# First experts' output stored in slot order; the attention's first pass gathers two rows per token

### What does this kernel compute?

```python
# x [1, 4096, 256] f32; 8 experts, top 2, I = 256; 16 heads of 16
def ffn(h):                       # h = layernorm(x), no weights
    logits = h @ router_weight
    top_vals, top_idx = top_k(logits, 2)
    w = zeros(T, E).at[arange(T)[:, None], top_idx].set(softmax(top_vals))
    gu = einsum('th,ehf->tef', h, gate_up_proj) + gate_up_proj_bias
    gate, up = minimum(gu[..., ::2], 7), clip(gu[..., 1::2], -7, 7)
    act = (up + 1) * gate * sigmoid(1.702 * gate)
    return einsum('te,teh->th', w, einsum('tei,eih->teh', act, down_proj) + down_proj_bias)

def attn(h):
    q, k, v = h @ Wq + bq, h @ Wk + bk, h @ Wv + bv          # 16 heads of 16
    q, k = rope(q), rope(k)
    score = einsum('blhd,bmhd->bhlm', q, k) / sqrt(16)       # no softmax
    return einsum('bhlm,bmhd->blhd', score, v) @ Wo + bo

x = x + 0.5 * ffn(layernorm(x))
x = x + attn(layernorm(x))
x = x + 0.5 * ffn(layernorm(x))
```

### What was edited?

In the first experts, SyncE stores each tile's `ysb` by a plain transfer to `y_dram[0]` in slot order (71 x 128 rows) in place of GpSimd's scatter. In the attention's first pass GpSimd gathers, for each group of two 128-token tiles, the two rows of each token by four indirect transfers of 128 rows of 1 KB, with the slots of the tokens as indices (the routing's `rows` are copied into `sidx` as integers). A group's buffer is filled again once the group before last has been added, as before. GpSimd rotates no more: VectorE runs `rotate_whole` for all groups. ScalarE's high part of the q and k weights is taken inside the experts' loop's tail, not after it. The second experts and the last pass stay as they were. `rotate_whole` is among the functions printed above.

```diff
@@ -165,7 +165,7 @@
     with ctx:
 
         xn_dram = [scratch(f"xn_dram{n}", [T, H]) for n in range(2)]
-        y_dram = [scratch(f"y_dram{n}", [T * TOPK, H]) for n in range(2)]
+        y_dram = [scratch(f"y_dram{n}", [rows, H]) for n, rows in enumerate((FULL * P, T * TOPK))]
         q_dram = scratch("q_dram", [P, NT, H])
 
 
@@ -326,7 +326,7 @@
 
         L = [Layer(0), Layer(1)]
         A = Norm(2)
-        qk_ps, qk_sb, rot_parts, rot_done = sem("qk_ps"), sem("qk_sb"), sem("rot_parts"), sem("rot_done")
+        qk_ps, qk_sb, rot_done = sem("qk_ps"), sem("qk_sb"), sem("rot_done")
         rot_cos, g_used = sem("rot_cos"), sem("g_used")
         q_stored = [sem("q_stored_a"), sem("q_stored_b")]
         q_loaded = [sem(f"q_loaded_{j}") for j in range(4)]
@@ -338,7 +338,7 @@
         x_v = x.rearrange("b (p i) h -> p (b i) h", p=P)
         out_v = out.rearrange("b (p i) h -> p (b i) h", p=P)
         xn_v = [d.rearrange("(p i) h -> p i h", p=P) for d in xn_dram]
-        y_v = [d.rearrange("(p i k) h -> p i k h", p=P, k=TOPK) for d in y_dram]
+        y_v = y_dram[1].rearrange("(p i k) h -> p i k h", p=P, k=TOPK)
 
         def pair(v, g):
 
@@ -411,17 +411,14 @@
                     sp.wait_ge(L[n].scattered[k], 16 * sum(halves(s) for s in range(k, NP, RING)))
 
 
-            wait_scattered(0)
-            for b in range(2):
-                sp.dma_start(ybuf[:, b], pair(y_v[0], b)).then_inc(L[0].y_loaded[b], 16)
+            for t in range(NP):
+                for u in range(halves(t)):
+                    sp.wait_ge(L[0].y_sb, evicted(t, u))
+                    sp.dma_start(y_dram[0][(2 * t + u) * P:(2 * t + u + 1) * P, :],
+                                 ysb[:, t % RING, u, :]).then_inc(L[0].scattered[t % RING], 16)
             sp.wait_ge(qk_lo, 1)
             load_folded(wv, Wv, bv, out_w_loaded)
             sp.dma_start(wo, Wo.rearrange("(c p) o -> p c o", p=P)).then_inc(out_w_loaded, 16)
-            with sp.Fori(0, NG // 2 - 1) as it:
-                for b in range(2):
-                    g = it * 2 + b
-                    sp.wait_ge(L[0].y_used, g + 1)
-                    sp.dma_start(ybuf[:, b], pair(y_v[0], g + 2)).then_inc(L[0].y_loaded[b], 16)
 
 
             sp.wait_ge(L[0].y_used, NG)
@@ -441,12 +438,12 @@
 
             wait_scattered(1)
             for j in range(4):
-                sp.dma_start(ybuf[:, j], pair(y_v[1], j)).then_inc(L[1].y_loaded[j], 16)
+                sp.dma_start(ybuf[:, j], pair(y_v, j)).then_inc(L[1].y_loaded[j], 16)
 
             def finish(g, j, more):
                 sp.wait_ge(L[1].y_used, g + 1)
                 if more:
-                    sp.dma_start(ybuf[:, j], pair(y_v[1], g + 4)).then_inc(L[1].y_loaded[j], 16)
+                    sp.dma_start(ybuf[:, j], pair(y_v, g + 4)).then_inc(L[1].y_loaded[j], 16)
                 sp.dma_start(pair(out_v, g), pair(xs, g)).then_inc(out_stored, 16)
 
             with sp.Fori(0, NG // 4 - 1) as it:
@@ -525,27 +522,28 @@
                     if s + RING < NP:
                         pool.wait_ge(l.x_lo, turned(s))
                         gather(s + RING)
-                    if s >= 2:
+                    if n == 1 and s >= 2:
                         scatter(s - 2)
-                for s in range(NP - 2, NP):
-                    scatter(s)
+                if n == 1:
+                    for s in range(NP - 2, NP):
+                        scatter(s)
 
             experts(0)
             pool.wait_ge(qk_hi, 1)
             low(qk_w[1], qk_raw, qk_w[0]).then_inc(qk_lo, 1)
 
 
-            def first_pass(g, j, it):
-                if isinstance(g, int) and g >= NG - 2:
-                    return
-                v = qk[:, j % 2].rearrange("p u (h j c) -> p u h j c", j=HD // 2, c=2)
-                pool.wait_ge(rot_cos, g + 1)
-                pool.wait_ge(rot_parts, g + 1)
-                r, i = v[:, :, :, 0:ROT, 0], v[:, :, :, 0:ROT, 1]
-                nc.gpsimd.tensor_tensor(r, r, rotr, ALU.subtract)
-                nc.gpsimd.tensor_tensor(i, i, roti, ALU.add).then_inc(rot_done, 1)
-
-            stages(pool, first_pass)
+            for k in range(RING):
+                pool.wait_ge(L[0].scattered[k], 16 * sum(halves(t) for t in range(k, NP, RING)))
+            for g in range(NG):
+                b = g % 2
+                wait(pool, L[0].y_used, g - 1)
+                for u in range(2):
+                    for c in range(TOPK):
+                        at = (2 * g + u) * TOPK + c
+                        pool.indirect_dma_start(ybuf[:, b, u, c, :], None, y_dram[0],
+                                                bass.IndirectOffsetOnAxis(ap=sidx[:, at:at + 1], axis=0)
+                                                ).then_inc(L[0].y_loaded[b], 16)
 
             pool.wait_ge(mid_dve, 3)
             for b in range(2):
@@ -726,6 +724,9 @@
                 body(1)
                 with act.Fori(2, (NP - 1) // RING) as it:
                     body(it)
+                if l is L[0]:
+                    act.wait_ge(qk_folded, 1)
+                    nc.scalar.activation(qk_w[0][:, :, :], qk_raw, ACT.Copy).then_inc(qk_hi, 1)
                 for s in range((NP - 1) // RING * RING + 1, NP - 2):
                     step(s, (s - 1) % RING, (s - 1) // RING)
 
@@ -745,8 +746,6 @@
 
             gates(0)
             experts(L[0])
-            act.wait_ge(qk_folded, 1)
-            nc.scalar.activation(qk_w[0][:, :, :], qk_raw, ACT.Copy).then_inc(qk_hi, 1)
 
 
             def xT_high(g, b):
@@ -1389,6 +1388,7 @@
                 st.done(v.tensor_scalar(sign[:, :], second[:, :], -1.0, 0.5, ALU.mult, ALU.add))
                 st.done(v.tensor_scalar(second[:, :], second[:, :], 0.5, None, ALU.mult))
                 if n == 0:
+                    st.done(v.tensor_copy(sidx[:, 0:NQ], rows))
                     split_biases()
 
             def experts(l):
@@ -1467,7 +1467,7 @@
 
             def combine(l, g, j, k, between=None):
 
-                dve.wait_ge(l.y_loaded[j], 16 * (k + 1))
+                dve.wait_ge(l.y_loaded[j], (64 if l is L[0] else 16) * (k + 1))
 
                 def add(c):
                     return v.tensor_tensor(pair(xs, g), pair(xs, g), ybuf[:, j, :, c, :], ALU.add)
@@ -1485,16 +1485,6 @@
                 dve.wait_ge(A.x_hi, g + 1)
                 v.tensor_tensor(xT[1][:, b], ps[:, b, :].rearrange("p (u c t) -> p u c t", u=2, c=KC),
                                 xT[0][:, b].bitcast(F32), ALU.subtract).then_inc(A.x_lo, 1)
-
-            def rotate(g, b):
-
-                dve.wait_ge(qk_sb, g + 1)
-                wait(dve, rot_done, g)
-                w = ps[:, 2 + 2 * b:4 + 2 * b, :].rearrange("p u (h j c) -> p u h j c", j=HD // 2, c=2)
-                sin = cst[:, bass.ds(g * 2 * ROT + C_SIN, 2 * ROT)].rearrange("p (u j) -> p u j", u=2)[
-                    :, :, None, :].to_broadcast([P, 2, 2 * HEADS, ROT])
-                v.tensor_tensor(rotr, w[:, :, :, 0:ROT, 1], sin, ALU.mult)
-                v.tensor_tensor(roti, w[:, :, :, 0:ROT, 0], sin, ALU.mult).then_inc(rot_parts, 1)
 
             def rotate_whole(g, b):
 
@@ -1517,7 +1507,7 @@
 
                 def turn():
                     if not (static and g < 2):
-                        rotate(g - 2, b)
+                        rotate_whole(g - 2, b)
                 if not (static and g == NG - 1):
                     combine(L[0], g + 1, 1 - b, it * 2 + (j + 1) // 2, turn)
                 else:
@@ -1532,7 +1522,7 @@
             dve.wait_ge(L[0].y_used, 1)
             v.memset(xn_a[:, :, :, 0:1], 1.0)
             moments(A, 0, 0)
-            st.stages(12, first_pass)
+            st.stages(16, first_pass)
             for g in (NG - 2, NG - 1):
                 rotate_whole(g, g % 2)
             dve.wait_ge(out_w_loaded, 80)
```

### What does the profiler show before the change?

One profiled execution on the slowest core, in us unless ns is written; L12 is line 12 of the kernel. 1 busy time (PEld: TensorE's weight loads), 2 busy tenths in 40 slices (PEclk: granted clock), 3 DMA queues, 4 the chain that ended last, 5 costly groups with the idle time before them and its releaser, 6 DMA issues.

```text
span 705.6 us, 13213 instructions
## 1 busy us (share of the span) xinstructions
PE 594.3 (84%) x3712; PEld 514.3 (73%) x3713; DVE 442.7 (63%) x1113; ACT 324.8 (46%) x696; POOL 360.0 (51%) x385
## 2 busy tenths in 40 slices
PE   2753799999999999889998999399999999999600
PEld 1542688888888887768887898177888888888500
DVE  6866855555555664477874987766555555555266
ACT  3663344554554454367673443234545545545300
POOL 2776167777777665233431000035777777766400
PEclk9985699999999999999999999679999999999955
DMA  8992034333333231535442442112332333223199
GB/s 307 327 281 59 9 98 142 94 95 96 102 98 96 88 97 47 161 121 168 145 162 81 137 148 90 16 38 76 94 103 90 98 101 98 91 88 90 43 346 367
DMA packets 52601, 87.97 MB, mean 125 GB/s; under 512 B 16229, under 2 KB 32020, under 8 KB 52055
## 3 DMA queue, kind: packets, MB, share of 16 engines
q1 hardware_dynamic: 17568, 39.52, 17.0%
q0 software_dynamic: 13664, 35.42, 16.4%
q10 hardware_dynamic: 21334, 12.61, 5.8%
HBM read 53.94 MB, written 35.39 MB: 127 GB/s over the span
## 4 chain that ended last, share of the span: by engine, by line
PE 74%; DVE 12%; DMA 8%; issue 2%; ACT 2%; POOL 1%; ACTq 0%; SPq 0%; DVEq 0%; POOLq 0%
PE ps L844 17%; PE ps L846 17%; PE ps L845 17%; PE ps L835 10%; PE ps L1059 4%; DMA work<-y_dram 4%; PE ps L839 3%; PE ps L869 2%; DMA xn_dram<-work 2%; DVE xs L1473 2%; PE ps L918 1%; DVE work L1255 1%; DVE work L1372 1%; PE ps L861 1%; PE ps L907 1%
## 5 line engine op out<-in xcount | busy, mean ns | idle before, releaser
L517 POOL DMA_INDIRECT y_dram<-work,sidx x142 | 142.7, 1005 | 70.5 <-issue 44.5
L509 POOL DMA_INDIRECT work<-xn_dram,gidx x142 | 143.1, 1008 | 44.8 <-issue 40.8
L844 PE MATMUL ps<-up_hi,xT_hi 128*128 x284 | 118.0, 416 | 0.4 <-DVE xT_lo L1403 0.2
L846 PE MATMUL ps<-up_hi,xT_lo 128*128 x284 | 111.5, 393 | 0.0
L845 PE MATMUL ps<-up_lo,xT_hi 128*128 x284 | 111.0, 391 | 0.0
L835 PE MATMUL ps<-cst,work 128*128 128x128 f32 x688 | 103.0, 272 | 5.2 <-ACT work L586 3.5
L690 ACT ACTIVATE work<-ps 128x256 f32<-128x256 f32 x142 | 54.7, 386 | 101.5 <-PE ps L846 101.4
L1425 DVE TENSOR_SCALAR work<-ps 128x256 f32<-128x256 f32 x142 | 59.7, 420 | 60.8 <-ACT work L690 60.3
L700 ACT ACTIVATE work<-ps,slot_gate 128x256 f32<-128x256 f32 x142 | 59.8, 471 | 80.4 <-PE ps L846 80.4
L835 PEld LDWEIGHTS ps<-cst,work 128*128 128x128 f32 x688 | 82.5, 140 | 18.8 <-issue 5.9
L844 PE MATMUL ps<-dn_hi,aT_hi 128*128 x284 | 91.2, 321 | 0.0
(11 more groups left out here) (168 smaller groups left out, 1125.6 us busy)
## 6 DMA issues: line engine op xcount, KB each, us to landing
work<-y_dram SPq DMA_DIRECT2D x32, 512.0 KB, 4.1
xn_dram<-work ACTq DMA_DIRECT2D x29, 255.0 KB, 3.0
xs<-L_attn_x SPq DMA_DIRECT2D x4, 1024.0 KB, 8.7
work<-q_dram SPq DMA_DIRECT2D x16, 256.0 KB, 2.8
out<-xs SPq DMA_DIRECT2D x16, 256.0 KB, 5.9
q_dram<-work ACTq DMA_DIRECT2D x15, 256.0 KB, 2.2
work<-xn_dram,gidx POOLq DMA_INDIRECT x142, 2.8
y_dram<-work,sidx POOLq DMA_INDIRECT x142, 2.5
```

What stands on the lines that cost most here:

```text
L509: pool.indirect_dma_start(xg[:, k, u, 1:H + 1], None, xn_dram[n], bass.IndirectOffsetOnAxis(ap=gidx[:, 2 * s + u:2 * s + u + 1], axis=0)). ...
L517: pool.indirect_dma_start(y_dram[n], bass.IndirectOffsetOnAxis(ap=sidx[:, 2 * s + u:2 * s + u + 1], axis=0), ysb[:, k, u, :], None, bounds ...
L844: nc.tensor.matmul(out, st_hi, mv_hi, start=start, stop=False)
L846: return nc.tensor.matmul(out, st_lo, mv_hi, start=False, stop=stop)
```

### How fast was the old version?

| | |
|---|---|
| time, median of 3 | 707.85 us (707.31 to 708.3) |
| the profiled execution | 708.11 us, span 705.6 us |
| PE busy | 594.3 us (84%) |
| DVE busy | 442.7 us (63%) |
| POOL busy | 360.0 us (51%) |
| ACT busy | 324.8 us (46%) |
| POOL scatters (L517), both layers | x142, 142.7 us busy |
| POOL gathers (L509), both layers | x142, 143.1 us busy |
| issue to landing, median | gather 2.8 us, scatter 2.5 us, `q_dram` store of 256 KB 2.2 us, `y_dram` load of 512 KB 4.1 us |
| first experts, a pair of tiles on the chain | 5.27 us (the transposes at 197.37 and 202.64 us) |
| first pass, a group on the chain | 5.02 us (L1059 at 315.40 and, 11 groups on, at 370.67 us) |
| adds of a group (L1473) | begin at 289.23, 292.59, 296.12, 302.25, 307.12, 312.18, 317.33 us |
| VectorE's rotation of the last groups (L1506, L1507, L1511, L1512) | about 0.49, 0.48, 0.55, 0.48 us |
| chain that ended last | PE 74%, DVE 12%, DMA 8% |

### What was predicted before the run?

The first attention pass, bounded by TensorE at 5.02 us a group, becomes bounded by GpSimd's gathers and their two-buffer loop. Handoff 2, next groups 2.5, 12 steady groups 4, clock and contention 1: +9.5 us, 717.4 us, between 711 and 725.

### Faster or slower?

Slower: a run takes 2.4% more time than it did.

The changed kernel takes 724.68 us (723.2 to 726.54, 8 runs) against 707.58 us for the one before in the same runs: ratio 1.0244, 95% interval 1.0224 to 1.0264. It is 17.1 us slower. The profiled execution took 723.44 us, with a span of 721.6 us.

A forecast was written before the change was run, and what follows sets the result against it.

The forecast's parts named there:

- GpSimd's freed time in the experts is worth nothing: First experts' loop: TensorE runs back to back, two tiles in about 5.27 us, never waiting for GpSimd; time doesn't move.
- The gathers lose about 2 us at the handoff and 2.5 until the third group: First pass's start: four gathers land at 291.2, 2 us lost; second and third groups at GpSimd's pace, about 2.5 more.
- The steady step is set by the gathers' loop over two buffers and by GpSimd, 5.2 us, with jitter 5.4: First attention pass: GpSimd's issues 5.24 us, two-buffer loop 5.2 a group; 5.4 taken, +0.35 us over 12 groups, 4 us.
- about 5.4 us: First attention pass: VectorE's own work per group, risen by 1.0 us with the rotation moved to it.
- 1 us for the clock: Whole kernel: allowance of 1 us for the clock and contention together in the forecast sum.
- The way to the other side: First attention pass: GpSimd's issue gaps close, gathers run ahead, TensorE still paces, 706 us; faster was given 0.05.

### Why was the prediction right on the direction and short on the size?

The change made the kernel 17.1 us slower (724.68 against 707.58 us, ratio 1.0244). The prediction was 717.4 us within 711 to 725, so the time lies inside the range by 0.3 us, and the loss is 1.8 times the 9.5 us forecast. The direction and the start were forecast for reasons that the runs bear out. The term that makes most of the loss was too small and tied to the wrong limit; that the time still fell inside the range is owed to the range's width.

**Main cause.** With the subtract and the add moved to VectorE, the attention's first pass is paced less by TensorE than by a loop between VectorE and ScalarE: VectorE's moments, ScalarE's eviction, normalisation and cosine, then VectorE's subtract, add and second add, and the next moments. TensorE waits for VectorE's low part behind them, 12.7 us in the changed kernel against 2.8 before, and its share of the chain that ended last fell in the pass from 98% to under a quarter. With the rotation put on VectorE alone, the transfers left as they were, the kernel took 721.09 us against 708.22, 12.9 us more, and its groups 3 to 15 took 70.85 us, as in the changed kernel (70.63; before 60.11). The gathers without VectorE's subtract and add took 713.88 us, 5.7 us more. The two add up to 18.6, near the measured 17.1.

**"GpSimd's freed time in the experts is worth nothing": right.** With the stores alone the kernel took 706.99 us against 708.22, ratio 0.9991 with an interval that holds 1. GpSimd was 76% busy there and now waits for more than half of the stretch, but TensorE was never waiting for it.

**"The gathers lose about 2 us at the handoff and 2.5 until the third group": right to half a microsecond.** From the last eviction to the first add it was 9.53 us instead of 7.46 (with the plain stores alone 6.27), and from the first group's add to the fourth's 16.00 instead of 13.02 us. Two buffers were loaded at once before; now each group needs four issues of 1.26 us in a row.

**"The steady step is set by the gathers' loop over two buffers and by GpSimd, 5.2 us, with jitter 5.4": the step that failed.** It named the wrong limit and mis-sized the term: 0.35 us over 12 groups, 4 us, where 0.88 over 12 groups, 10.5 us, was measured. The step was 5.89 us on average, and 5.79 over the last eight of these groups, where the granted clock was 1.00 before and after. With the gathers but without the two operations and their wait it was 5.14 on average and 5.01 over the last eight, against 4.99 before: there the gathers cost next to nothing. They took 1.26 us each, where the prediction had 1.31 from the experts' rows. GpSimd even waited 11.7 us for VectorE from 314 to 375 us.

**What went wrong in sizing VectorE.** The prediction put its work at "about 5.4 us" a group and took that for its length. As a sum of operations that was right: those of groups 3 to 15 come to 65.2 us, 5.4 a group. But their ends overlap, so that VectorE was busy for 58.2 us, 4.85 a group (before 47.5, 3.96), and the step was longer than either, for the waits stand in the same order as the work. VectorE's subtract must wait for ScalarE's cosine, which stands behind the moments that VectorE has just ended and behind ScalarE's eviction, q store and normalisation: 0.5 us of wait in each step, with short waits of 0.15 us around the moments. With GpSimd idle in the pass, two operations of the same size on spare data and no wait made a step of 5.33 us on average, the wait without the operations 5.25, both 5.90. Over the last eight groups, at clock 1.00, they cost 3.1 and 2.6 us alone and 6.3 together: the idle time that VectorE had before (8.8 us from 314 to 375 us ahead of the sine products) took in only a part of each. Why the wait cost anything while VectorE still had idle time isn't settled; in that run TensorE and the loop through the cosine took turns on the chain.

**"1 us for the clock": not separated, but small over groups 3 to 15.** The granted clock dips when the pass starts in both kernels: before, to 0.60 from 294 to 298 us, after TensorE had been busy for 0.52 us from 290 to 294; in the changed kernel to 0.50 from 298 to 302 us (1.2 GHz of 2.4), after it had been busy for 0.82 us from 294 to 298. The changed kernel has a second dip, to 0.70 from 314 to 318 us, where the one before has 1.00. Its mean over groups 3 to 7 was 0.93, and from 7 to 15 1.00. Had groups 3 to 7 lost the same 0.80 us each as the eight behind them, they would have lost 3.2 us; they lost 4.1. By this estimate the dip holds about 0.9 of the 10.5 us. The run with the rotation alone has the dip too (0.93), and its groups 3 to 7 took 6.16 us each, the eight behind them 5.78. No run holds the clock fixed, so its share at the start stays open.

**The way to the other side**, issue gaps that close, didn't come: they stayed at 0.30 us.

### What carries over to other kernels?

Before work is moved to an engine that "has idle time", lay out that engine's step in order, with each wait that the moved work brings, and compare that length with the bottleneck's step; busy time summed from the rows is only its lower bound. Idle time of an engine takes in only a part of what is added: here two operations of 0.97 us together cost 0.39 us a group, and a wait of 0.5 us cost 0.32, while VectorE still had idle time left. Two costs measured apart are compared with their sum in a stretch at one granted clock: over all 12 groups these were 3.9 and 2.9 us alone and 10.7 together, over the eight at clock 1.00 3.1 and 2.6 against 6.3. An engine relieved off the critical path gives nothing back, and indirect transfers in place of one plain load cost most where the buffers are first filled.

### What did the runs show of the hardware?

An operation of VectorE with both inputs in SBUF and one of GpSimd that reads SBUF held each other up in two kernels. When both were released by the same event, VectorE's 128x512 add took 1.43 us instead of 0.69 and GpSimd's 128x320 add 1.38 us instead of 0.92. The lengths fit one engine standing still until the other is nearly done: GpSimd's operation ran from 346.00 to 346.92, and VectorE's, begun at 346.04, ended at 347.47; GpSimd's next, begun at 346.86, ended at 348.24, 0.77 us after VectorE's. Both kernels made VectorE's second add coincide with GpSimd's rotation, one by two more operations on VectorE, one by a wait for the cosine, and the mean of VectorE's adds rose from 685 to 1032 and 959 ns. Over groups 7 to 15, at clock 1.00, they took 6.4 and 4.9 us more than the kernel before; the same two additions with GpSimd idle took 3.1 and 2.6. So about half of their excess came from the collision. The Trainium skill, page "SBUF — State Buffer", section "Who interferes with whom", says that a VectorE instruction with two SBUF inputs contends with a GpSimd instruction that reads SBUF; these rows agree.

A gather can be held up too. Of the 64 gathers in the changed kernel's pass 59 took 0.95 to 0.98 us, and five took 1.16 to 1.29. These five began while a VectorE operation with two SBUF inputs still had 0.34 to 0.47 us to run; where it had at most 0.14 us left, or began after the gather, the gather was not longer. In the kernel with the gathers but without the subtract and the add six more show the same (1.19 to 1.29 us). VectorE's adds were not slower: 693 ns on average, 687 with no gather in the pass. The Trainium skill, in that same section, says that a probe showed `tensor_tensor` not stalling DMA, and gives as an inferred reason that descriptor generation needs the write interface of the shared ports. For these eleven gathers the measurement differs; it doesn't show which part of the gather waited.

In the pass GpSimd issued an indirect gather of 128 rows of 1 KB in 0.96 us, where nothing held it up, plus a gap of 0.30 us. In the first experts a gather took 1.02 us with scatters between them and 1.00 without.
